# A two-layer token mixer on one core: the full-width matrix products of a slot put together, the expert sum reordered, the middle loop written out

## The chip, the core and the metric

One core of one Trainium2 chip runs the whole program. The metric is device time in microseconds of one execution, the median of three. TensorE (PE, with its weight loads PEld), VectorE (DVE), ScalarE (ACT), GpSimd (POOL) and the queue engine SyncE (SP) each run their own program in order and wait for each other on semaphores.

## The reference

The input is x of 32 images, 128 channels, 32 x 32 pixels. Two layers are applied; each adds a convolution-like and a feed-forward-like part to x.

```python
# layer 0
x = x + rnn(_ln_c(x))     # per pixel, in order of pixels, batch 32:
#   inp = z - tanh(z), z = BN(x) @ w_in.T + b_in           (128 -> 256)
#   h   = tanh(inp @ w_ih.T + b_ih + b_hh + h @ w_hh.T)    (512 wide, 1024 steps)
#   out = h @ w_out.T + b_out                              (512 -> 128)
t = t + moe(_ln_t(t))     # 8 experts of 128 x 128 with biases; softmax router, the 2 best, weights summing to 1
# layer 1
x = x + conv(_ln_c(x))    # per image row, in order of rows: relu(conv9(x_row + last_row) + bias), 9 taps, 128 x 128
t = t + rnn2(_ln_t(t))    # y = sigmoid(BN(t @ W.T) + y @ V.T), 128 wide, 1024 steps, batch 32
```

`_ln_c` and `_ln_t` normalise each pixel over its 128 channels. Everything is float32.

## The kernel before

The program has three stages. The first loads x, normalises it and gathers the statistics of layer 0's batch norm. The middle stage does layer 0 and the convolution of layer 1, the last stage is the second recurrence. The change touches the middle stage only.

The middle stage is a pipeline of 270 slots (`slot`, one on each of the four engines). A slot takes a group of 4 steps x 32 images = 128 tokens through each part, each part `LAG` slots behind: `z` (the product into `bZ`, ScalarE's tanh `TH`, VectorE's `INP`), `rnn` 1 slot later (four recurrence steps), `moe` 2 later (output product `WOUT` into `bM`, tokens `TC`, transpose and router t1 into `bT`, gate on VectorE, split `TCH`/`TCL` on GpSimd, six expert products), `put` 3 later (the gate-weighted sum of the experts, its normalisation, transposes back), `conv` 11 later (27 tap products for two groups, 14 in the slot s=1 and 13 in the slot s=0 after it), `ln` 13 and `wx` 14 later (normalised tokens of layer 1 stored for the last stage, and the statistics of their product with `FWT`). Slots 14 to 253 have all parts.

`run` writes the slots in pairs (s = 0, 1); equal pairs become one hardware loop (`Fori`), where slot numbers are register values: two loops, of 3 pairs (slots 4 to 9) and of 120 pairs (slots 14 to 253). The others are written out.

The order on each engine is written by hand; nothing else schedules it. `step(t)` is one step of the recurrence:

- TensorE (line 872): waits for `H` of the step before (`h_sb`), 16 products with `WHH` (line 880), then 8 products with `WIH` for the next step (`inputs`, line 868). Float32 products leave two records each, so 32 and 16. All of them write 32 partitions of a bank: four run side by side, one in each group of 32 columns of the array.
- ScalarE (line 518): tanh of the bank into `HTOK` (line 521), then copies the biases `BG` into the bank (line 510).
- VectorE (line 654): `state(t)` transposes `HTOK` into `H` (line 658).

Between the steps TensorE's slot does, in this order: step 0; output product `WOUT` (line 901, 32 records) and the expert biases `GTX` x `EB4` onto `bT` (line 907, 8 records); step 1; `wx` (line 917, 8) and `z` (line 925, 16); step 2, at its end; then full-width work, t1 (line 934) and the convolution taps (line 957); step 3, which ends with `inputs(0)` for the next slot; then full-width work again: six expert products (line 950) and four transposes, t5, t2, t3 (lines 982, 985, 986) and t4 (line 994). All but the full-width ones write 32 columns each.

VectorE's slot: H of step 0; statistics of the `ln` tokens (lines 667, 669); `TC` (line 676); experts 0 and 1, H of step 1, experts 2 to 5 (lines 688, 690, two accumulators `ACC`, which ScalarE has filled with t1's tokens and the expert biases at line 528, and `ACC2`); `LTOK` (line 702); `INP` (line 707); H of step 2; statistics of wx (line 714, every second slot); experts 6 and 7; the sum `ACC` + `ACC2` (line 719); statistics of the sum and of t1 (lines 722 to 729); the normalised sum `XLT` (line 732); the router's logits (line 736), H of step 3, the gate chain (lines 739 to 764).

ScalarE also copies the results of the transposes into `X`, `CI` and `LC` (lines 551, 553, 563) at a slot's end and applies the relu of the convolution (`Y`, line 540) after step 2. GpSimd gathers `XIN` (line 409), makes the operands of the convolution, the inverse square roots (lines 451 to 472), and adds `Y` to `X` (`T3C`, line 478).

Of the kernel before, what the change touches and what calls it, by code (L numbers as in the profile page):

```python
# [13 lines left out]
STEPS = 4  # L14
# [6 lines left out]
NE = 8  # L21
# [25 lines left out]
def metaformer(nc, x, w_inT, b_in, w_ihT, b_ih, w_hhT, b_hh, w_outT, b_out, gamma0, beta0,  # L47
# [8 lines left out]
    with ctx:  # L56
# [159 lines left out]
        def run(body):  # L216

            def over(eng):
                for p0, n in SEGS:
                    def pair(p, base):  # L220
                        for s in (0, 1):
                            body(p * 2 + s, s, stages_in(base + s), stages_in(base + s + 1))
                    if n == 1:
                        pair(p0, 2 * p0)
                    else:
                        with eng.Fori(p0, p0 + n) as p:
                            pair(p, 2 * p0)
            return over
# [118 lines left out]
        def _(pool):  # L347
# [82 lines left out]
            def slot(i, s, on, nxt):  # L430
# [15 lines left out]
                if "z" in nxt:  # L446
                    wait_first(pool, z_ps, i, pool_waits)
                    gather(i + 1, 1 - s)
# [9 lines left out]
                if "moe" in on:  # L458
# [3 lines left out]
                    nc.gpsimd.tensor_tensor(TCL[:, :], TC[:, :], TCH[:, :], ALU.subtract).then_inc(tcl_ready, 1)  # L462
                if "put" in on:
# [9 lines left out]
                if "conv" in on and not first:  # L473
# [4 lines left out]
                    nc.gpsimd.tensor_tensor(t3, here, Y[:, bass.ds(b0, 2 * IMGS), :], ALU.add).then_inc(t3c_ready, 1)  # L478
                    wait_first(pool, t3c_ready, (q >> 1) + 1, pool_waits)
# [10 lines left out]
        def _(act):  # L490
# [24 lines left out]
            def slot(i, s, on, nxt):  # L515
# [9 lines left out]
                if "put" in on:  # L525
                    act.wait_ge(acc_ps, n + 1)
                    act.wait_ge(t23_ps, n)
                    nc.scalar.copy(ACC[:, :], bT[:, 0:C]).then_inc(acc_sb, 1)  # L528
# [8 lines left out]
                step(2)  # L537
                if "conv" in on and (s + LAG["conv"]) % 2 == 1:
# [4 lines left out]
                if "moe" in on:  # L543
                    step(3)
                    act.wait_ge(mx_ready, o + 1)
                    nc.scalar.activation(EX[:, :], MX[:, 0:1], ACT.Exp, scale=-1.0, bias=MX[:, 1:2]).then_inc(e_ready, 1)
                else:
                    step(3)
# [36 lines left out]
        def _(dve):  # L585
# [65 lines left out]
            def slot(i, s, on, nxt):  # L651
# [8 lines left out]

                state(0)
                if is_late(i) and i == LATE:
                    nc.vector.bn_aggr(MV4[:, :], WXS[:, 0:EARLY, :].rearrange("p t s -> p (t s)"))
                if "ln" in on:
                    tok = tokens_at(s, on)
                    dve.wait_ge(t4_ps, l + 1)
                    nc.vector.bn_stats(ST3[:, :], tok).then_inc(st3, 1)
                    wait_first(dve, st3, l + 1, dve_waits)
                    nc.vector.bn_aggr(MV3[:, :], ST3[:, :]).then_inc(mv3_ready, 1)  # L669
                if "moe" in on:  # L670
# [9 lines left out]
                def experts(es):  # L680

                    for e in es:
                        src = EPS_BANKS[e // 4][:, (e % 4) * C:(e % 4 + 1) * C]
                        acc = (ACC, ACC2)[e % 2]
                        if e >= 2:
                            dve.wait_ge(comb, NE * n + e - 1)
                        if e == 1:
                            ins = nc.vector.tensor_scalar(ACC2[:, :], src, GR[:, 1:2], None, ALU.mult)
                        else:
                            ins = nc.vector.scalar_tensor_tensor(acc[:, :], src, GR[:, e:e + 1], acc[:, :], ALU.mult, ALU.add)  # L690
                        ins.then_inc(comb, 1)

                if "put" in on:
                    dve.wait_ge(acc_sb, n + 1)
                    dve.wait_ge(moe_ps, n + 1)
                    experts(range(0, 2))
                state(1)
                if "put" in on:
                    experts(range(2, 6))
                if "ln" in on:  # L700
                    dve.wait_ge(r3_ready, l + 1)
                    nc.vector.tensor_scalar(LTOK[:, :], tok, MV3[:, 0:1], R3[:, 0:1],  # L702
                                            ALU.subtract, ALU.mult).then_inc(l_tok, 1)
                if "z" in on:
# [5 lines left out]
                    last.then_inc(inp_ready, 1)  # L710
                state(2)
                if "wx" in on and s != LAG["wx"] % 2:
# [3 lines left out]
                if "put" in on:  # L716
                    experts(range(6, NE))
                    dve.wait_ge(comb, NE * n + NE)
                    nc.vector.tensor_tensor(ACC[:, :], ACC[:, :], ACC2[:, :], ALU.add).then_inc(comb_done, 1)
# [5 lines left out]
                if "moe" in on:  # L725
# [3 lines left out]
                    nc.vector.bn_aggr(MV1[:, :], ST1[:, :]).then_inc(mv1_ready, 1)  # L729
                if "put" in on:  # L730
# [3 lines left out]
                if "moe" in on:  # L734
# [5 lines left out]
                    state(3)  # L740
# [25 lines left out]
                else:  # L766
                    state(3)
# [39 lines left out]
        def _(pe):  # L807
# [49 lines left out]
            def slot(i, s, on, nxt):  # L857
# [14 lines left out]
                def step(t):  # L872
# [13 lines left out]
                    if t == STEPS - 1 and "z" in on:  # L886
                        pe.wait_ge(inp_ready, i + 1)
                        inputs(0, s)
# [3 lines left out]
                if "moe" in on:  # L892
# [6 lines left out]
                    for k in range(KH):  # L899
                        for m in groups:  # L900
                            last = mm(bM[m, 0:TOK], WOUT[:, k, m], H[:, s, k, :, :].rearrange("p s b -> p (s b)"),  # L901
                                      start=(k == 0), stop=(k == KH - 1), skip_group_check=True)
                    last.then_inc(o_ps, 1)
                if "put" in on:
                    pe.wait_ge(gt_sb, n + 1)
                    for m in groups:
                        last = mm(bT[m, 0:C], GTX[:, m], EB4[:, :], start=False, stop=True, skip_group_check=True)
                    last.then_inc(acc_ps, 1)
                step(1)
                if "wx" in on:  # L910
                    if "z" in on:
# [182 lines left out]
```

## Time and profile before

| | |
|---|---|
| median of 3 runs | 3781.1 us (3779.41 to 3782.17) |
| profiled execution | 3777.97 us, span 3775.8 us |
| granted clock of TensorE over the span | 0.992 |
| PE / PEld busy | 3625.4 us (96%) / 3032.2 us (80%) |
| DVE / ACT / POOL busy | 2469.8 (65%) / 1494.8 (40%) / 1357.8 us (36%) |
| DMA queue of instructions | 161 packets, 2.64 MB |
| shortest transfer, lt_rows<-LC, issue to landing | 1.6 us |

The span falls into the first stage (about 150 us), the middle stage (to about 3120 us) and the last. Busy times are unions of the records of an engine; products overlap, so a busy TensorE is not one at its peak, and the distance from one start to the next tells more than a duration. In the timeline a row is a merged run of equal instructions; what stands in brackets at its end is the idle time of the engine before it, and what ended it.

### The profile page before, as it was taken

The numbers are of one execution on the slowest core, as the hardware profiler recorded it, in microseconds if no ns is written. First come the engines' busy times: TensorE is split into PE (matmuls) and PEld (weight loads), VectorE is DVE, ScalarE is ACT, GpSimd is POOL, SyncE is SP. The second block draws the span as 40 slices with busy tenths as digits, with TensorE's granted clock in tenths as the row PEclk, the third lists the DMA queues.
The fourth block names the chain that finished last, engine by engine and source line by source line (L and its number), as shares of the span: only waits on it lengthen the run. The fifth ranks groups of instructions, "written<-read, shape, count | busy, mean of one in ns | idle before, by whom it ended". The sixth has DMA issues, their size and how long they took to land. (4 is left out here: it accounts for less than half of the span.)

```text
span 3775.8 us, 224561 instructions
## 1 busy us (share of the span) xinstructions
PE 3625.4 (96%) x88978; PEld 3032.2 (80%) x88978; DVE 2469.8 (65%) x10716; ACT 1494.8 (40%) x5317; POOL 1357.8 (36%) x3151
## 2 busy tenths in 40 slices
PE   6799999999999999999999999999999999989987
PEld 5679988889999889898899898898998985444444
DVE  8777777777777777777777777777777772111111
ACT  8633333333333333333343333333333332333332
POOL 6434444444444444444444444444444441000000
PEclk8899999999999999999999999999999999999999
DMA  5100000000000000000000000000000001121112
GB/s 173 54 8 12 12 11 11 11 11 12 11 11 11 11 11 12 11 11 11 11 11 12 11 11 11 11 12 11 11 11 11 11 14 32 53 76 53 53 51 61
DMA packets 219010, 90.06 MB, mean 24 GB/s; under 512 B 139952, under 2 KB 205904, under 8 KB 218704
## 3 DMA queue, kind: packets, MB, share of 16 engines
q1 hardware_dynamic: 218832, 87.28, 8.9%
q8 instruction: 161, 2.64, 0.3%
q14 instruction: 17, 0.14, 0.0%
HBM read 53.70 MB, written 33.55 MB: 23 GB/s over the span
## 5 line engine op out<-in xcount | busy, mean ns | idle before, releaser
L880 PE MATMUL bank<-WHH,H 128*32 128x128 f32 x32768 | 1098.7, 275 | 7.8 <-DVE H L658 7.8
L880 PEld LDWEIGHTS bank<-WHH,H 128*32 128x32 f32 x32768 | 853.7, 110 | 122.2 <-issue 40.9
L868 PE MATMUL bank<-WIH,INP 128*32 128x128 f32 x16384 | 635.8, 273 | 1.5 <-DVE INP L707 1.5
L521 ACT ACTIVATE HTOK<-bank 128x128 f32<-128x128 f32 x1024 | 285.0, 278 | 702.7 <-PE bank L880 685.6
L690 DVE SCALAR_TENSOR_TENSOR ACC<-bank,GR,ACC 128x128 f32<-128x128 f32 x1792 | 514.9, 336 | 1.1 <-ACT ACC L528 0.7
L868 PEld LDWEIGHTS bank<-WIH,INP 128*32 128x32 f32 x16384 | 468.9, 110 | 1.9 <-DVE INP L707 1.8
L1037 PEld LDWEIGHTS bank<-Y,VT 128*32 128x32 f32 x8192 | 162.2, 108 | 319.7 <-ACT Y L576 311.4
L790 DVE TENSOR_SCALAR bank<-INP,SH 128x512 f32<-128x512 f32 x66 | 49.6, 754 | 506.2 <-ACT Y L576 506.2
L576 ACT ACTIVATE Y<-bank 128x32 f32<-128x32 f32 x1024 | 203.0, 198 | 417.1 <-PE bank L1037 417.1
L658 DVE STREAM_TRANSPOSE H<-HTOK 128x128 f32<-128x128 f32 x1024 | 315.0, 308 | 65.0 <-issue 37.4
L1045 PE MATMUL bank<-INP 128*32 128x512 bf16 (+1 forms) x4096 | 349.9, 345 | 3.0 <-issue 3.0
L957 PE MATMUL bank<-CCH,CWL 128*128 128x256 f32 x1152 | 349.6, 303 | 2.2 <-DVE LTOK L702 2.2
L957 PE MATMUL bank<-CCH,CWH 128*128 128x256 f32 x1152 | 349.6, 303 | 1.5 <-DVE LTOK L702 1.5
L957 PE MATMUL bank<-CCL,CWH 128*128 128x256 f32 x1152 | 338.8, 294 | 0.0
L1037 PE MATMUL bank<-Y,VT 128*32 128x32 f32 x8192 | 276.4, 207 | 57.6 <-issue 4.5
L465 POOL TENSOR_SCALAR V<-MV 128x1 f32<-128x1 f32 x256 | 56.7, 221 | 760.2 <-DVE MV L724 760.2
L510 ACT COPY bank<-BG 128x128 f32<-128x128 f32 x1026 | 278.3, 271 | 38.5 <-PE bank L848 5.8
L901 PE MATMUL bank<-H,WOUT 128*32 128x128 f32 x8192 | 270.6, 273 | 0.8 <-ACT LC L563 0.8
L1021 PE MATMUL bank<-XR,ACC 128*32 128x64 f32 x4032 | 267.4, 354 | 3.0 <-issue 3.0
L451 POOL TENSOR_SCALAR V<-MV 128x1 f32<-128x1 f32 x256 | 56.8, 222 | 479.5 <-DVE MV L669 479.4
L950 PE MATMUL bank<-EWH,TCH 128*128 128x512 f32 x512 | 229.0, 447 | 0.0
L901 PEld LDWEIGHTS bank<-H,WOUT 128*32 128x32 f32 x8192 | 226.1, 110 | 1.3 <-issue 1.0
(157 smaller groups left out, 7035.9 us busy)
## 6 DMA issues: line engine op xcount, KB each, us to landing
CI<-in_x SPq DMA_DIRECT2D x64, 256.0 KB, 2.6
XR<-in_x SPq DMA_DIRECT2D x32, 512.0 KB, 4.7
lt_rows<-LC SPq DMA_DIRECT2D x256, 64.0 KB, 1.6
XR<-lt_rows SPq DMA_DIRECT2D x32, 512.0 KB, 3.8
out<-X SPq DMA_DIRECT2D x8, 2048.0 KB, 10.0
WHH<-in_w_hhT SPq DMA_DIRECT2D x1, 1024.0 KB
X<-in_conv_w SPq DMA_DIRECT2D x1, 576.0 KB
WIH<-in_w_ihT SPq DMA_DIRECT2D x1, 512.0 KB
```

Source lines behind the costliest of these rows:

```text
L510: nc.scalar.copy(bPRE[t % 2][:, 0:128], BG[:, :]).then_inc(bias_ready, 1)
L521: nc.scalar.activation(HTOK[:, :], bPRE[t % 2][:, 0:128], ACT.Tanh).then_inc(tanh_done, 1)
L658: nc.vector.transpose(H[:, 1 - s, :, t, :], HTOK[:, :].rearrange("p (k i) -> p k i", k=KH)).then_inc(h_sb, 1)
L690: ins = nc.vector.scalar_tensor_tensor(acc[:, :], src, GR[:, e:e + 1], acc[:, :], ALU.mult, ALU.add)
L868: mm(pre[B * j:B * j + B, 0:128].rearrange("p (k i) -> p k i", k=KH), INP[:, par, k, t * B:(t + 1) * B], of_group(WIH[:, k, :], j), start= ...
L880: last = mm(bPRE[t % 2][B * j:B * j + B, 0:128].rearrange("p (k i) -> p k i", k=KH), H[:, ph, k, pt, :], of_group(WHH[:, k, :], j), start= ...
L901: last = mm(bM[m, 0:TOK], WOUT[:, k, m], H[:, s, k, :, :].rearrange("p s b -> p (s b)"), start=(k == 0), stop=(k == KH - 1), skip_group_ch ...
L950: return mm(EPS_BANKS[h][:, :], tok[:, :], w4[:, 512 * h:512 * h + 512], start=(k == 0), stop=(k == 2))
L957: last = mm(bC[:, 0:2 * TOK].rearrange("p (b w) -> p b w", w=WW), w4[:, at * C:(at + 1) * C], tok[:, half, :, at:at + WW], start=(k == 0), ...
L1021: last = mm(bank[h][m, at:at + PIECE * B].rearrange("p (w b) -> p w b", b=B), FWST[:, m], src, start=False, stop=True, skip_group_check=True)
L1037: last = mm(bank[w // 16][m, (w % 16) * B:(w % 16 + 1) * B], VT[:, m], YS[:, (w - 1) % WW, :], start=False, stop=True, skip_group_check=True)
L1045: mm(bank[6][m, 0:WARM if piece is None else WARM_PIECE], ZERO[:, m], ZERO[:, 0:WARM if piece is None else WARM_PIECE], start=True, stop=True)
```

## The change

On TensorE the output product is split: three quarters stay after step 0, the last quarter (`output(KH - 1, KH)`) goes after step 1. `wx` and the expert biases move from after steps 1 and 0 to after step 2, with `inputs(0)` behind them. `wx` now waits for `INP` of its own slot (`inp_ready` at i + 1 instead of i). Step 3 comes next, and then t1, the taps, the experts and the transposes stand in one run. t1 waits for `comb_done` of its slot instead of `acc_sb`, and the experts no longer wait for it. The fourth transpose waits for the first or the second half of `T3C`.

On VectorE the experts are summed one after the other in the one accumulator `ACC2`, and `bT` (tokens and expert biases) is added last, straight from its bank. They are spread over the slot in a new order; H of step 3 stands ahead of `XLT`. On ScalarE the copy of `bT` into `ACC` is gone, and the relu comes after step 3. On GpSimd the gather of `XIN` moves behind `TCH`/`TCL`, and `T3C` is made in two halves. In `run` the loop is replaced by written-out pairs on all four engines.

```diff
@@ -220,11 +220,8 @@
...
                             body(p * 2 + s, s, stages_in(base + s), stages_in(base + s + 1))
-                    if n == 1:
-                        pair(p0, 2 * p0)
-                    else:
-                        with eng.Fori(p0, p0 + n) as p:
-                            pair(p, 2 * p0)
+                    for p in range(p0, p0 + n):
+                        pair(p, 2 * p)
             return over
@@ -443,9 +440,6 @@
...
                     operands(q >> 1, b0, row, 0)
-                if "z" in nxt:
-                    wait_first(pool, z_ps, i, pool_waits)
-                    gather(i + 1, 1 - s)
                 if "ln" in on:
@@ -460,6 +454,9 @@
...
                     nc.gpsimd.tensor_tensor(TCL[:, :], TC[:, :], TCH[:, :], ALU.subtract).then_inc(tcl_ready, 1)
+                if "z" in nxt:
+                    wait_first(pool, z_ps, i, pool_waits)
+                    gather(i + 1, 1 - s)
                 if "put" in on:
@@ -475,8 +472,11 @@
...
                     t3 = T3C[:, :].rearrange("p (b w) -> p b w", w=WW)
-                    nc.gpsimd.tensor_tensor(t3, here, Y[:, bass.ds(b0, 2 * IMGS), :], ALU.add).then_inc(t3c_ready, 1)
-                    wait_first(pool, t3c_ready, (q >> 1) + 1, pool_waits)
+                    for k in range(2):
+                        nc.gpsimd.tensor_tensor(t3[:, k * IMGS:(k + 1) * IMGS, :],
+                                                X[:, bass.ds(b0 + k * IMGS, IMGS), bass.ds(row * WW, WW)],
+                                                Y[:, bass.ds(b0 + k * IMGS, IMGS), :], ALU.add).then_inc(t3c_ready, 1)
+                    wait_first(pool, t3c_ready, q + 1, pool_waits)
                     nc.gpsimd.tensor_copy(here, t3).then_inc(x3_ready, 1)
@@ -522,10 +522,6 @@
...
                 step(0)
-                if "put" in on:
-                    act.wait_ge(acc_ps, n + 1)
-                    act.wait_ge(t23_ps, n)
-                    nc.scalar.copy(ACC[:, :], bT[:, 0:C]).then_inc(acc_sb, 1)
                 step(1)
@@ -535,17 +531,15 @@
...
                 step(2)
+                step(3)
                 if "conv" in on and (s + LAG["conv"]) % 2 == 1:
...
                 if "moe" in on:
-                    step(3)
                     act.wait_ge(mx_ready, o + 1)
                     nc.scalar.activation(EX[:, :], MX[:, 0:1], ACT.Exp, scale=-1.0, bias=MX[:, 1:2]).then_inc(e_ready, 1)
-                else:
-                    step(3)
                 if "put" in on:
@@ -658,6 +652,16 @@
...
 
+                def expert(e):
+
+                    src = EPS_BANKS[e // 4][:, (e % 4) * C:(e % 4 + 1) * C]
+                    if e == 0:
+                        ins = nc.vector.tensor_scalar(ACC2[:, :], src, GR[:, 0:1], None, ALU.mult)
+                    else:
+                        dve.wait_ge(comb, NE * n + e)
+                        ins = nc.vector.scalar_tensor_tensor(ACC2[:, :], src, GR[:, e:e + 1], ACC2[:, :], ALU.mult, ALU.add)
+                    ins.then_inc(comb, 1)
+
                 state(0)
@@ -665,8 +669,16 @@
...
                     nc.vector.bn_stats(ST3[:, :], tok).then_inc(st3, 1)
+                if "put" in on:
+                    dve.wait_ge(moe_ps, n + 1)
+                    expert(0)
+                if "ln" in on:
                     wait_first(dve, st3, l + 1, dve_waits)
                     nc.vector.bn_aggr(MV3[:, :], ST3[:, :]).then_inc(mv3_ready, 1)
+                if "put" in on:
+                    for e in range(1, 4):
+                        expert(e)
+                state(1)
                 if "moe" in on:
@@ -677,30 +689,14 @@
...
 
-                def experts(es):
-
-                    for e in es:
-                        src = EPS_BANKS[e // 4][:, (e % 4) * C:(e % 4 + 1) * C]
-                        acc = (ACC, ACC2)[e % 2]
-                        if e >= 2:
-                            dve.wait_ge(comb, NE * n + e - 1)
-                        if e == 1:
-                            ins = nc.vector.tensor_scalar(ACC2[:, :], src, GR[:, 1:2], None, ALU.mult)
-                        else:
-                            ins = nc.vector.scalar_tensor_tensor(acc[:, :], src, GR[:, e:e + 1], acc[:, :], ALU.mult, ALU.add)
-                        ins.then_inc(comb, 1)
-
-                if "put" in on:
-                    dve.wait_ge(acc_sb, n + 1)
-                    dve.wait_ge(moe_ps, n + 1)
-                    experts(range(0, 2))
-                state(1)
-                if "put" in on:
-                    experts(range(2, 6))
+                if "put" in on:
+                    expert(4)
                 if "ln" in on:
...
                                             ALU.subtract, ALU.mult).then_inc(l_tok, 1)
+                if "put" in on:
+                    expert(5)
                 if "z" in on:
@@ -708,15 +704,20 @@
...
                     last.then_inc(inp_ready, 1)
+                if "put" in on:
+                    expert(6)
                 state(2)
+                if "put" in on:
+                    expert(7)
                 if "wx" in on and s != LAG["wx"] % 2:
...
                 if "put" in on:
-                    experts(range(6, NE))
                     dve.wait_ge(comb, NE * n + NE)
-                    nc.vector.tensor_tensor(ACC[:, :], ACC[:, :], ACC2[:, :], ALU.add).then_inc(comb_done, 1)
+                    dve.wait_ge(acc_ps, n + 1)
+                    dve.wait_ge(t23_ps, n)
+                    nc.vector.tensor_tensor(ACC[:, :], ACC2[:, :], bT[:, 0:C], ALU.add).then_inc(comb_done, 1)
                 if "put" in on:
@@ -727,6 +728,7 @@
...
                     nc.vector.bn_aggr(MV1[:, :], ST1[:, :]).then_inc(mv1_ready, 1)
+                state(3)
                 if "put" in on:
@@ -737,7 +739,6 @@
...
                     nc.vector.max(MX[:, :], LG[:, :]).then_inc(mx_ready, 1)
-                    state(3)
                     wait_first(dve, mx_ready, o + 1, dve_waits)
@@ -763,8 +764,6 @@
...
                     dve.wait_ge(gr_ready, o + 1)
-                else:
-                    state(3)
 
@@ -883,9 +882,13 @@
...
                         inputs(t + 1, 1 - s)
-                    if t == STEPS - 1 and "z" in on:
-                        pe.wait_ge(inp_ready, i + 1)
-                        inputs(0, s)
+                def output(a, b):
+
+                    for k in range(a, b):
+                        for m in groups:
+                            last = mm(bM[m, 0:TOK], WOUT[:, k, m], H[:, s, k, :, :].rearrange("p s b -> p (s b)"),
+                                      start=(k == 0), stop=(k == KH - 1), skip_group_check=True)
+                    return last
 
@@ -896,27 +899,10 @@
...
                             pe.wait_ge(lc_sb, l)
-                    for k in range(KH):
-                        for m in groups:
-                            last = mm(bM[m, 0:TOK], WOUT[:, k, m], H[:, s, k, :, :].rearrange("p s b -> p (s b)"),
-                                      start=(k == 0), stop=(k == KH - 1), skip_group_check=True)
-                    last.then_inc(o_ps, 1)
-                if "put" in on:
-                    pe.wait_ge(gt_sb, n + 1)
-                    for m in groups:
-                        last = mm(bT[m, 0:C], GTX[:, m], EB4[:, :], start=False, stop=True, skip_group_check=True)
-                    last.then_inc(acc_ps, 1)
+                    output(0, KH - 1)
                 step(1)
-                if "wx" in on:
-                    if "z" in on:
-                        pe.wait_ge(inp_ready, i)
-                    pe.wait_ge(wxs, w >> 1)
-                    pe.wait_ge(lc_sb, w + 1)
-                    half = TOK * ((s + LAG["wx"]) % 2)
-                    for m in groups:
-                        last = mm(bZ[m, 256 + half:256 + half + TOK], FWT[:, m], LC[:, 1 - s, :], start=True, stop=True,
-                                  skip_group_check=True)
-                    last.then_inc(wx_ps, 1)
+                if "moe" in on:
+                    output(KH - 1, KH).then_inc(o_ps, 1)
                 if "z" in on:
@@ -926,10 +912,29 @@
...
                 step(2)
+                if "wx" in on:
+                    if "z" in on:
+                        pe.wait_ge(inp_ready, i + 1)
+                    pe.wait_ge(wxs, w >> 1)
+                    pe.wait_ge(lc_sb, w + 1)
+                    half = TOK * ((s + LAG["wx"]) % 2)
+                    for m in groups:
+                        last = mm(bZ[m, 256 + half:256 + half + TOK], FWT[:, m], LC[:, 1 - s, :], start=True, stop=True,
+                                  skip_group_check=True)
+                    last.then_inc(wx_ps, 1)
+                if "put" in on:
+                    pe.wait_ge(gt_sb, n + 1)
+                    for m in groups:
+                        last = mm(bT[m, 0:C], GTX[:, m], EB4[:, :], start=False, stop=True, skip_group_check=True)
+                    last.then_inc(acc_ps, 1)
+                if "z" in on:
+                    pe.wait_ge(inp_ready, i + 1)
+                    inputs(0, s)
+                step(3)
                 if "moe" in on:
...
                     if "put" in on:
-                        pe.wait_ge(acc_sb, n + 1)
+                        pe.wait_ge(comb_done, n + 1)
 
@@ -967,10 +972,7 @@
...
                     taps(1, split)
-                step(3)
                 if "moe" in on:
-                    if "put" in on:
-                        pe.wait_ge(comb_done, n + 1)
                     pe.wait_ge(tcl_ready, o + 1)
@@ -987,7 +989,7 @@
...
                         keep_warm(4)
-                    pe.wait_ge(t3c_ready, ((l + 1) >> 1) + 1)
+                    pe.wait_ge(t3c_ready, l + 2)
                     if "put" not in nxt:
```

## Rows read from the trace of the kernel before

**Rows 1.** Windows, one slot (s=0): length, then busy us (records) by engine, clock.
```profile
core 0: us, PE busy (x) PEld busy (x) DVE busy (x) ACT busy (x) POOL busy (x), PEclk, DMA share, GB/s
...
1484.01:1495.56 11.55, 11.55 (x283) 10.32 (x282) 8.69 (x41) 4.78 (x16) 4.22 (x10) 1.00 0.02 6
```

**Rows 2.** Timeline, TensorE, one slot (s=1): start us, us, engine, line, operation, records [idle].
```profile
1495.55 0.81 PEld L880 LDWEIGHTS bank<-WHH,H 128*32 128x32 f32 x32 [0.17 <-issue]
...
1496.45 0.62 PE L868 MATMUL bank<-WIH,INP 128*32 128x128 f32 x16
...
1496.89 1.06 PE L901 MATMUL bank<-H,WOUT 128*32 128x128 f32 x32
...
1497.76 0.40 PE L907 MATMUL bank<-EB,GTX 128*32 128x128 f32 x8
...
1500.82 0.62 PE L868 MATMUL bank<-WIH,INP 128*32 128x128 f32 x16
...
1501.37 0.50 PE L934 MATMUL bank<-IDRW,TC 128*128 128x136 f32 x2
...
1501.62 0.36 PE L957 MATMUL bank<-CCH,CWH 128*128 128x256 f32 x1
...
1503.38 0.28 PE L957 MATMUL bank<-CCL,CWH 128*128 128x256 f32 x1
...
1503.59 1.08 PE L880 MATMUL bank<-WHH,H 128*32 128x128 f32 x32
...
1505.04 0.50 PE L950 MATMUL bank<-EWH,TCH 128*128 128x512 f32 x1
...
1505.37 0.40 PE L950 MATMUL bank<-EWL,TCH 128*128 128x512 f32 x1
...
1506.54 0.27 PE L982 MATMUL bank<-IDRW,LTOK 128*128 128x128 f32 x1
...
1507.07 0.81 PEld L880 LDWEIGHTS bank<-WHH,H 128*32 128x32 f32 x32 [0.17 <-issue]
```

**Rows 3.** Timeline, VectorE, the same slot.
```profile
1497.01 0.31 DVE L658 STREAM_TRANSPOSE H<-HTOK 128x128 f32<-128x128 f32 x1
...
1498.65 0.45 DVE L676 SCALAR_TENSOR_TENSOR TC<-bank,BOUT,XR 128x128 f32<-128x128 f32 x1 [0.81 <-PE bank L901]
...
1499.02 0.34 DVE L690 SCALAR_TENSOR_TENSOR ACC<-bank,GR,ACC 128x128 f32<-128x128 f32 x1
...
1500.90 0.41 DVE L702 TENSOR_SCALAR LTOK<-bank,MV,R 128x128 f32<-128x128 f32 x1
...
1501.22 0.60 DVE L707 SCALAR_TENSOR_TENSOR INP<-bank,ZB,TH 128x128 f32<-128x128 f32 x2
...
1502.28 0.59 DVE L690 SCALAR_TENSOR_TENSOR ACC<-bank,GR,ACC 128x128 f32<-128x128 f32 x2
...
1502.90 0.29 DVE L719 TENSOR_TENSOR ACC<-ACC 128x128 f32<-128x128 f32 x1
```

**Rows 4.** Timeline, the next slot (s=0), behind the loop's branch.
```profile
1509.04 0.31 DVE L658 STREAM_TRANSPOSE H<-HTOK 128x128 f32<-128x128 f32 x1 [0.32 <-issue]
...
1511.26 0.30 DVE L658 STREAM_TRANSPOSE H<-HTOK 128x128 f32<-128x128 f32 x1
...
1511.62 0.81 PEld L880 LDWEIGHTS bank<-WHH,H 128*32 128x32 f32 x32 [0.24 <-DVE H L658]
```

**Rows 5.** Timeline, a slot outside the loops, early in the stage.
```profile
166.83 0.40 PE L907 MATMUL bank<-EB,GTX 128*32 128x128 f32 x8
...
167.08 0.45 DVE L676 SCALAR_TENSOR_TENSOR TC<-bank,BOUT,XR 128x128 f32<-128x128 f32 x1 [0.55 <-PE bank L901]
...
168.36 0.62 PE L925 MATMUL bank<-XIN,WINS 128*32 128x128 f32 x16
...
169.05 0.63 ACT L534 ACTIVATE TH<-bank,ZB 128x128 f32<-128x128 f32 x2 [0.29 <-PE bank L925]
...
169.72 0.60 DVE L707 SCALAR_TENSOR_TENSOR INP<-bank,ZB,TH 128x128 f32<-128x128 f32 x2
```

## The prediction

> **What bounds the kernel now.** I read the windows first: in a slot of the middle stage TensorE is busy for the whole of it, 11.55 of 11.55 us, at the full granted clock (1.00, the 2.4 GHz level) [rows 1]. Busy only says that products follow each other closely, so next came TensorE's timeline, from start to start. It has two kinds of products: of 32 columns (four groups of columns side by side: the recurrence, its inputs, the output product, the expert biases) and full-width ones (transposes, convolution taps, experts). In the slot that begins at 1495.56 (call its start T; s=1, 14 taps; the first load is at 1495.55, its product 0.01 later), taken from start to start [rows 2]: 32 records of 32 columns cost 0.89 (WHH) or 0.87 (WOUT), so 0.027 a record; 16 cost 0.44; 8 cost 0.22. But the 16 records before the first transpose take 0.55 (1500.82 to 1501.37), 0.11 to 0.12 more, and the first full product in a group has a long first step too: 0.33 for the first expert product against 1.17 / 5 = 0.234 for each of the five after it. On the way back the last tap takes 0.21 (1503.38 to 1503.59) against 1.76 / 13 = 0.135 for the others, 0.08 more. So a change of width costs about 0.12 going in, 0.10 in the first product where that is an expert product, and 0.08 to 0.09 coming out. There are four changes in a slot: in before t1, out after the taps, in before the experts, out at the slot's end. The rest of a slot is plain work, and waits are rare: the only one that the timeline shows is WHH for H at step 2 of the other slot, 1511.62, which starts 0.06 after its H is written (1511.26 + 0.30) and costs 0.17 [rows 4]; that is why the s=0 slot is 11.55 long though it has one tap (0.13) less.
>
> **The new order with no wait at all.** From T: WHH 0.89, WIH 0.44, three quarters of WOUT 0.66, so step 1 at T+1.99; then 0.88 + 0.43 + WOUT's last quarter 0.22 + Z 0.44, so step 2 at T+3.96; 0.87 + 0.43 + wx 0.22 + biases 0.22 + inputs(0) 0.43, so step 3 at T+6.13; 0.88 + 0.12 (going in) + t1 0.25, taps 1.97 less the 0.08 of coming out = 1.89, so the experts at T+9.27; 6 x 0.234 = 1.40, then 1506.54 to 1507.07 = 0.53 for the four transposes with the last way out. Sum 11.20 for s=1, and 11.07 for s=0; mean 11.135 against (11.55 + 11.51) / 2 = 11.53, 11.51 being 1507.07 less 1495.56 [rows 1, 2]. Of these 0.395 us, 0.12 + 0.10 + 0.09 = 0.31 are the two changes of width that go, and 0.085 the step-2 wait (0.17 in every second slot). What is queued on the other engines decides how much of it is kept.
>
> **The steps of the recurrence.** WHH of one step must wait for tanh and the transpose into H. From the end of a WHH (the next WIH's start, 1496.45) to H's start is 0.56, H takes 0.31 and WHH follows 0.06 later [rows 2 to 4]: 0.93. The new order leaves 1.10, 1.09 and 1.30 between WHH's end and the next step, so none waits if VectorE is free. After step 0 it is: in the s=1 slot H comes at T+1.45 (1497.01), done at T+1.76, wanted at T+1.93. Behind it VectorE now has ST3's statistics, expert 0, the aggregate and experts 1 to 3 ahead of the next H. They are serial now, each on the one before: a dependent operation follows 0.37 after (two experts and the sum: 1502.28 to 1502.90 = 0.62 = 0.25 + 0.37) [rows 3], where two accumulators gave 0.25. H to expert 1 about 0.85, two more at 0.37 and 0.26 for the last: H of step 1 not before T+1.45 + 1.85 = T+3.30. Its own chain gives T+1.99 + 0.88 + 0.56 = T+3.43. So the serial sum is hidden, by 0.1. I cost it at nothing.
>
> **Where a new wait stands.** wx is moved behind step 2, and its wait is raised from INP of the slot before to INP of this slot. Queued behind it on TensorE are the biases, inputs(0), step 3 and all full-width work: everything. Z starts at T+3.52, wx is wanted 0.44 + 0.87 + 0.43 = 1.74 after Z's start. INP is limited twice. (a) By tanh: from Z's start to TH 0.69, to INP 0.67 more, 0.60 for INP, 0.06 to TensorE: 2.02 [rows 4, 5], 0.28 late. (b) By VectorE's queue: TC starts once WOUT is done, 0.25 after the start of the product behind it in a slot outside the loops (166.83 to 167.08) [rows 5]; here the product behind it is Z. Then TC to the next operation 0.37, expert 4 to LTOK 0.25, LTOK to expert 5 0.32, expert 5 to INP 0.25, INP 0.60, 0.06: 2.10 [rows 3], 0.36 late. I take 0.34 to 0.35: (b), with the spacings at their smaller readings. After it nothing else is late: comb_done, which t1 now waits for, comes at about T+6.9 (H of step 2 after expert 6, then expert 7, the statistics of wx, the sum), t1 is at T+7.5; the taps end at about T+9.5, from there to T3C's half by ScalarE's relu and GpSimd's add is some 1.4 to 1.5 us, experts and three transposes cover 1.75. Moving X's gather behind TCH/TCL on GpSimd brings R3 to LTOK in time and delays nobody: XIN is read a slot later. The removed copy of ACC frees ScalarE, which has room. Cover gone, each of these costs what it is late, every second slot for T3C.
>
> **What the written-out loop does.** With slots as constants the arithmetic on registers goes. It matters in one place: in the loops TC starts 0.89 after the product behind WOUT (1497.76 to 1498.65), outside them 0.25 [rows 2, 3, 5]. This 0.64 is now directly in front of INP; without it (b) would be 2.74. VectorE's H after the loop's branch (1509.04, T+1.97, with 0.32 of idle time) also becomes the T+1.45 of the other slot. On TensorE itself the branch costs nothing that I can see: the s=0 slot after it starts at 1507.07 with the same 0.17 of "issue" as the slot at 1495.55, which has no branch ahead of it [rows 2]. The price is fetching: the whole execution fetched 2.64 MB of instructions (the page's part on DMA queues), and it can only have been for what is written out, above all the last stage on TensorE, whose waits are ScalarE's. I cost it at nothing; rival 4 is what it costs if that is wrong.
>
> The Trainium skill (Runtime: NRT & Kernel Launch, Instruction fetch mechanics) says that a taken branch whose target has left the instruction window stops the engine for a fetch, and that straight code is streamed ahead of the engine. By that rule 120 branches fewer would be a gain of their own on TensorE. The trace disagrees for TensorE: equal idle time with and without the branch. The sum stays as it is.
>
> **Sum.** With 0.34 of waiting a slot is 11.135 + 0.34 = 11.475, 0.055 less than now; in the 242 slots 14 to 255, -13 us. In the 14 slots after them no Z and no such wait: -0.4 each at most, -5 us. The slots before 14 are bound by the gate chain on VectorE, where I expect nothing. -18 us on the profiled execution's 3777.97 (its span 3775.8 and 2.2 around it): 3760. The median of the runs is 3.1 above it: forecast 3763 us.
>
> **Rivals.**
> 1. The wait for INP is small or absent, since VectorE's spacings are shorter than in the loops or TensorE's gap is longer. At (a) alone, 0.28: 0.06 more a slot, -15 us: 3748. With no wait at all: -0.395 x 242 - 5 = -101: 3680. For it: outside the loops VectorE was quicker in every place that I saw. Against it: 0.69 + 0.67 + 0.60 are three operations that no order changes.
> 2. Slower: H of step 0 comes late, as in the s=0 slot now. ScalarE's three copies stand ahead of the first tanh, and VectorE's gate chain ahead of H. At T+1.97, H is written at T+2.28 and step 1 is at T+2.34 in place of T+1.99: 0.35 more, and since Z, TC and INP all move with it, the wait at wx stays whole. In every second slot +0.175 a slot on average: +42 - 18 = +24, 3805; in all, 3848. It decides from about T+1.61 on, and outweighs the gain from 0.055 us a slot. For it: rows 4. Against it: the idle time there is "issue", which goes with the branch.
> 3. TC stays at 0.89 although the loop is written out: 0.64 more each slot, +155 us: 3918. Rows 5 speak against it directly.
> 4. Fetching instructions stops an engine now and then. A stop as long as the shortest transfer on the page, 1.6 us from issue to landing, once in eight slots would be 30 x 1.6 = +48 us: 3811. Against it: the last stage runs so already.
> That the forecast's gain is halved or doubled by 0.05 us a slot is in its own range, 3740 to 3785.
>
> **Chances.** Forecast 0.50; rival 1 0.24 (two thirds of it near 3748, one third lower); rival 2 0.17; rivals 3 and 4 and anything else that is slower 0.09. The range 3690 to 3805 leaves out the lowest part of rival 1 and the upper part of the others. What a measurement can tell is 0.2%, 7.6 us: faster than 3773.5 holds most of the forecast's share (0.36 of 0.50) and all of rival 1: 0.60; within it 0.16; slower 0.24.
>
> **What would show it.** TensorE's timeline should have two changes of width a slot, with about 11.1 of plain work; PEld at the wx line idle about 0.3 us a slot, ended by VectorE's INP; no wait at WHH of steps 1 to 3; TC 0.25 after Z's start; H of step 0 at T+1.5 in both kinds of slot; the ACC sum before t1. A slot of 11.1 would show rival 1, idle time ahead of step 1 rival 2, TC late rival 3, idle time called "issue" on any engine rival 4. A slot longer than 11.53, or none shorter in spite of no wait at wx, makes the forecast wrong.

## The result: 1.6% slower

| | before | after |
|---|---|---|
| median | 3781.64 us | 3841.7 us |
| ratio | | 1.016 (1.0142 to 1.0178) |
| span of the profiled execution | 3775.8 us | 3841.3 us |
| end of the middle stage (its last transpose) | 3149.5 us | 3220.9 us |
| a slot, s=1 / s=0, by TensorE's starts (median of 17) | 11.51 / 11.57 us | 12.21 / 11.43 us |

I had forecast 3763 us, faster. The middle stage is 71.4 us longer and the last stage 5.9 us shorter. A pair of slots went from 23.08 to 23.64: 0.56 x 120 pairs = 67 us, so nearly all of it is in the two kinds of slot, and it is one of them that lost: the s=0 slot is as long as I had forecast (11.07 + 0.34 = 11.41), the s=1 slot is 0.67 over its 11.54.

TensorE is no longer always busy. The windows of the kernel after (length; busy us and records of PE, PEld, DVE, ACT, POOL; clock, DMA share, GB/s), and the page's line on instruction fetches; [rows 1] had no idle time:

```profile
1000.00:2000.00 1000.00, 968.38 (x23886) 876.31 (x23875) 780.31 (x3259) 345.89 (x1228) 432.47 (x1017) 1.00 0.07 15
...
q8 instruction: 698, 11.44, 1.2%
```

The clock is still 1.00. The waits of the same 1000 us, some 85 slots (who waited for whom: us in total, times, longest):

```profile
PEld bank L922 <- DVE INP L703: 37.6, 85, 0.6
PEld bank L879 <- DVE H L652: 28.1, 43, 0.7
PE bank L879 <- DVE H L652: 16.5, 38, 0.5
PEld bank L939 <- issue: 16.9, 85, 0.2
...
PE bank L922 <- DVE INP L703: 14.7, 84, 0.3
```

Two lines answer to the change. wx (L922) waits for INP in all 85 slots: the wait that I had forecast. WHH (L879) waits for H in 43, every second one: a wait that I had put down as a rival. Of the changes of width, seen as "issue" ahead of t1 (L939), one way in a slot is left.

First the forecast wait. TensorE, VectorE and the weight loads in the s=1 slot that starts at 1505.51 (start, us, engine, line, operation):

```profile
1509.69 0.62 PE L911 MATMUL bank<-XIN,WINS 128*32 128x128 f32 x16
...
1509.94 0.45 DVE L688 SCALAR_TENSOR_TENSOR TC<-bank,BOUT,XR 128x128 f32<-128x128 f32 x1
...
1511.14 0.60 DVE L703 SCALAR_TENSOR_TENSOR INP<-bank,ZB,TH 128x128 f32<-128x128 f32 x2
...
1511.80 0.16 PEld L922 LDWEIGHTS bank<-LC,FWT 128*32 128x32 f32 x8 [0.45 <-DVE INP L703]
```

TC is 0.25 after Z, no longer the 0.89 of [rows 3]; INP is 1.45 after Z, and wx 2.11 after it (the median is 2.10), where it was wanted at 1.74. Now the other wait, at step 1, in the s=1 slot at 1505.51 and in the s=0 slot at 1517.73:

```profile
1506.66 0.28 ACT L521 ACTIVATE HTOK<-bank 128x128 f32<-128x128 f32 x1 [0.41 <-PE bank L879]
...
1507.59 0.30 DVE L765 STREAM_TRANSPOSE GTX<-GQ 128x128 f32<-128x128 f32 x1
...
1507.82 0.26 DVE L652 STREAM_TRANSPOSE H<-HTOK 128x128 f32<-128x128 f32 x1
...
1508.13 0.81 PEld L879 LDWEIGHTS bank<-WHH,H 128*32 128x32 f32 x32 [0.72 <-DVE H L652]
...
1518.65 0.30 DVE L765 STREAM_TRANSPOSE GTX<-GQ 128x128 f32<-128x128 f32 x1
...
1518.88 0.28 ACT L521 ACTIVATE HTOK<-bank 128x128 f32<-128x128 f32 x1 [0.41 <-PE bank L879]
...
1519.26 0.31 DVE L652 STREAM_TRANSPOSE H<-HTOK 128x128 f32<-128x128 f32 x1 [0.31 <-ACT HTOK L521]
```

ScalarE's tanh is done 1.43 after the slot's start in both. In the second slot VectorE is idle and waits for it; in the first H is queued behind the gate chain's last operation, which ends at T+2.38. So step 1 starts at T+2.62 instead of T+1.99: 0.63 lost. The gate chain of an s=0 slot starts where it did (logits 1.57 before the slot's end, 1503.94 against 1505.51; 1.59 in the kernel before, 1517.05 against 1518.64), and ends 1.0 later. Here is why, VectorE's gate operations beside GpSimd's:

```profile
1504.47 0.88 POOL L476 TENSOR_TENSOR T3C<-X,Y 128x128 f32<-128x128 f32 x2 [0.57 <-ACT Y L537]
...
1504.92 0.46 DVE L746 CAST IXF<-IX 128x8 f32<-128x8 uint32 x1
...
1505.52 0.40 POOL L480 COPY X<-T3C 128x256 f32<-128x256 f32 x1 [0.17 <-POOL T3C L476]
1505.66 0.26 DVE L751 TENSOR_TENSOR G<-EX,G 128x1 f32<-128x1 f32 x1
...
1506.35 0.73 POOL L420 TENSOR_TENSOR CI<-CI,Y 128x256 f32<-128x256 f32 x1 [0.44 <-ACT CI L547]
...
1506.49 0.62 DVE L758 TENSOR_TENSOR GP<-GA,GB 128x8 f32<-128x8 f32 x1
...
1507.25 0.40 POOL L422 CAST CCH<-CI 128x256 fp32r<-128x256 f32 x1 [0.17 <-POOL CI L420]
1507.25 0.43 DVE L762 TENSOR_SCALAR GR<-GP,R 128x8 f32<-128x8 f32 x1
```

Each of these four VectorE operations has 8 elements or fewer and ends within 0.03 of the end of a GpSimd operation: IXF at 1505.38 (T3C 1505.35), G at 1505.92 (the copy 1505.92), GP at 1507.11 (CI 1507.08), GR at 1507.68 (CCH 1507.65). In the slot after, where GpSimd does nothing beside them, they take 0.17, 0.16, 0.17 and 0.22. The sum of the excess is 0.29 + 0.10 + 0.45 + 0.21 = 1.05, the lengthening of the chain. The time is booked as busy time of VectorE, so no list of waits shows it.

The Trainium skill (SBUF — State Buffer, Who interferes with whom) states this: VectorE and GpSimd share one pair of ports to SBUF under an exclusive lock. A VectorE operation with two SBUF inputs contends with a GpSimd operation that reads SBUF, a copy, cast or tensor-scalar contends when it runs in a two-port mode, and there the one that issues first keeps the pair for its whole length. G and GP have two SBUF inputs, IXF is a cast and GR a tensor-scalar, and the ends of all four agree with it; in which mode IXF and GR ran no trace shows.

### The profile page after: what moved, and what is told of

Same layout as the page of the kernel before. It is cut to its first block and busy times, and to the rows that moved or that the text cites. A ratio compares the mean times of both kernels' runs of the same rounds, so it can differ in the third digit from the quotient of the medians.

```text
span 3841.3 us, 208151 instructions
## 1 busy us (share of the span) xinstructions
PE 3596.2 (94%) x88978; PEld 3021.8 (79%) x88978; DVE 2610.4 (68%) x10716; ACT 1373.5 (36%) x5061; POOL 1402.3 (37%) x3279
## 3 DMA queue, kind: packets, MB, share of 16 engines
q8 instruction: 698, 11.44, 1.2%
q14 instruction: 177, 1.45, 0.1%
## 5 line engine op out<-in xcount | busy, mean ns | idle before, releaser
L879 PE MATMUL bank<-WHH,H 128*32 128x128 f32 x32768 | 1094.8, 274 | 60.8 <-DVE H L652 60.3
L879 PEld LDWEIGHTS bank<-WHH,H 128*32 128x32 f32 x32768 | 884.2, 110 | 140.9 <-DVE H L652 97.1
L662 DVE SCALAR_TENSOR_TENSOR ACC<-bank,GR,ACC 128x128 f32<-128x128 f32 x1792 | 611.3, 341 | 19.5 <-issue 0.4
L652 DVE STREAM_TRANSPOSE H<-HTOK 128x128 f32<-128x128 f32 x1024 | 301.5, 294 | 48.7 <-ACT HTOK L521 47.1
L889 PE MATMUL bank<-H,WOUT 128*32 128x128 f32 x8192 | 317.8, 273 | 2.9 <-ACT CI L547 2.1
L889 PEld LDWEIGHTS bank<-H,WOUT 128*32 128x32 f32 x8192 | 233.9, 110 | 5.1 <-issue 5.0
L962 PEld LDWEIGHTS bank<-CCH,CWL 128*128 128x128 f32 x1152 | 221.2, 192 | 2.2 <-DVE LTOK L696 1.4
```

The source lines that it names most:

```text
L652: nc.vector.transpose(H[:, 1 - s, :, t, :], HTOK[:, :].rearrange("p (k i) -> p k i", k=KH)).then_inc(h_sb, 1)
L662: ins = nc.vector.scalar_tensor_tensor(ACC2[:, :], src, GR[:, e:e + 1], ACC2[:, :], ALU.mult, ALU.add)
L879: last = mm(bPRE[t % 2][B * j:B * j + B, 0:128].rearrange("p (k i) -> p k i", k=KH), H[:, ph, k, pt, :], of_group(WHH[:, k, :], j), start= ...
L962: last = mm(bC[:, 0:2 * TOK].rearrange("p (b w) -> p b w", w=WW), w4[:, at * C:(at + 1) * C], tok[:, half, :, at:at + WW], start=(k == 0), ...
```

## The experiments

Each ratio is to the kernel before, executed again beside the experiment.

**The loops put back** into the changed kernel.

```diff
-                    for p in range(p0, p0 + n):
-                        pair(p, 2 * p)
+                    if n == 1:
+                        pair(p0, 2 * p0)
+                    else:
+                        with eng.Fori(p0, p0 + n) as p:
+                            pair(p, 2 * p0)
```

> The changed kernel with the two hardware loops back, nothing else. Theory A (the two new waits of the changed kernel are wx's for INP, 0.35 us a slot, and step 1's for H in the s=1 slot, 0.64; the written-out loop helped): TC is issued 0.6 late again, and stands directly ahead of INP, so wx waits 0.4 to 0.6 more in each of 240 slots: 3940 to 3990 us. Rival F (fetching the written-out code is what made the change slow): faster than 3842, near 3780 if it was all of it.

4031.63 us, 1.0654 (1.0623 to 1.0685), 190 us more than with the loops written out, more than I had expected. Rival F is out. TensorE's waits in its 1000 us, those called "issue" of 0.2 each left out, and VectorE where TC is late:

```profile
PEld bank L925 <- issue: 102.1, 80, 1.3
PE bank L925 <- DVE INP L706: 83.0, 80, 1.1
PEld bank L999 <- POOL T3C L479: 17.0, 40, 0.4
```

```profile
1501.78 0.31 DVE L655 STREAM_TRANSPOSE H<-HTOK 128x128 f32<-128x128 f32 x1
1502.78 0.46 DVE L691 SCALAR_TENSOR_TENSOR TC<-bank,BOUT,XR 128x128 f32<-128x128 f32 x1 [0.69 <-PE bank L892]
```

wx now starts 2.95 after Z (s=1) in place of 2.10: 0.64 by TC, and 0.2 more between the end of INP and wx, which I put down to the waits on registers in front of it. I had expected 0.4 to 0.6.

The 190 us are not this wait alone. The fourth transpose now waits for T3C, 0.42 in every second slot. And the wait for H is gone: there is none in the list, and in the s=1 slot that starts at 1511.07 step 1 is at T+1.99. The rows of that slot's start:

```profile
1510.31 0.86 POOL L479 TENSOR_TENSOR T3C<-X,Y 128x128 f32 x2 [1.23 <-ACT Y L540]
...
1510.74 0.46 DVE L755 TENSOR_SCALAR GA<-IOTA,IXF,G 128x8 f32<-128x8 f32 x1
...
1511.07 1.08 PE L882 MATMUL bank<-WHH,H 128*32 128x128 f32 x32
...
1512.57 0.73 POOL L423 TENSOR_TENSOR CI<-CI,Y  x1 [0.78 <-ACT CI L550]
...
1513.06 1.06 PE L882 MATMUL bank<-WHH,H 128*32 128x128 f32 x32
```

With registers in it CI starts at T+1.50, behind the gate chain, and not at T+0.84. Only GA is held up by much here: 0.46 for 0.29, ending 0.03 after T3C. So the slots are 12.39 (s=1: 0.85 more at wx, 0.63 less at step 1) and 12.71 (s=0: 0.87 and 0.42 more), a pair 1.46 longer than in the changed kernel: 175 us, and 6.6 us are in the last stage. The lateness of H needs the written-out loop as well as the new order.

**GpSimd's convolution operations made small**: CI, CCH, CCL, T3C and the copy to X work on one column of a row in place of 32 (part of the convolution is left out).

```diff
-                nc.gpsimd.tensor_tensor(ci, ci, Y[:, bass.ds(b0, 2 * IMGS), :], ALU.add).then_inc(ci_sum, 1)
+                nc.gpsimd.tensor_tensor(ci[:, :, 0:1], ci[:, :, 0:1], Y[:, bass.ds(b0, 2 * IMGS), 0:1], ALU.add).then_inc(ci_sum, 1)
...
```

> The changed kernel with GpSimd's five large operations of the convolution (CI, CCH, CCL, T3C, the copy to X) on one column of the row in place of 32, so that part of the convolution's operands and sums is left out. Theory A1 (VectorE's small gate operations with SBUF operands wait for a GpSimd operation to end; 1.0 us in each s=0 slot's gate chain, which makes H of step 0 late in the s=1 slot): IXF, GP and GR take 0.17, 0.17, 0.22 again, H of step 0 at T+1.5 in both slots, the s=1 slot 11.6 in place of 12.2: 3842 - 0.64 x 120 = 3765 (3750 to 3780). Rival B (the gate chain is late in itself, since t1 moved behind step 3): the step 1 wait stays, 3825 or more.

3762.39 us, 0.9943 (0.9921 to 0.9966): 79 us less than the changed kernel, and its slots are 11.56 and 11.43. The gate operations in both kernels, grouped over 1000 us (busy us, mean ns); after:

```profile
L758 DVE TENSOR_TENSOR GP<-GA,GB 128x8 f32<-128x8 f32 x84 | 31.1, 370 | 2.9
L762 DVE TENSOR_SCALAR GR<-GP,R 128x8 f32<-128x8 f32 x84 | 26.5, 315 | 0.0
...
L746 DVE CAST IXF<-IX 128x8 f32<-128x8 uint32 x84 | 25.2, 300 | 4.9 <-DVE IX L743 0.7
```

and with the small operations, with the two waits that are left on TensorE's loads:

```profile
L762 DVE TENSOR_SCALAR GR<-GP,R 128x8 f32<-128x8 f32 x87 | 19.6, 225 | 0.0
...
L746 DVE CAST IXF<-IX 128x8 f32<-128x8 uint32 x87 | 15.0, 173 | 5.1 <-DVE IX L743 0.7
L758 DVE TENSOR_TENSOR GP<-GA,GB 128x8 f32<-128x8 f32 x86 | 14.5, 168 | 2.9
...
PEld bank L922 <- DVE INP L703: 38.3, 87, 0.6
...
PEld bank L879 <- DVE H L652: 0.3, 1, 0.3
```

The wait for H is gone (0.3 us in 1000), the one for INP is untouched. Rival B is out. The kernel without the contention runs in the 3763 us that I had forecast for the change. That it comes so close is in part luck: its span is 15.1 us under that of the kernel before, where I had forecast 18, and 5.5 of the 15.1 us are in the last stage, of which the forecast expected nothing.

**H of step 0 ahead of the gate chain's tail**: GP, GR and GQ in the next slot behind H of step 0, expert 3 and GTX behind H of step 1.

```diff
                 state(0)
+                if "put" in on:
+                    dve.wait_ge(gate, 5 * n + 5)
+                    nc.vector.tensor_tensor(GP[:, :], GA[:, :], GB[:, :], ALU.add).then_inc(g_ready, 1)
...
-                    for e in range(1, 4):
+                    for e in range(1, 3):
                         expert(e)
                 state(1)
+                if "put" in on:
+                    expert(3)
...
+                    nc.vector.transpose(GTX[:, :], GQ[:, :, :].rearrange("p q e -> p (q e)")).then_inc(gt_sb, 1)
```

> The changed kernel with the last four gate operations (GP, GR, GQ, GTX) moved into the next slot on VectorE, behind H of step 0, GTX behind H of step 1 and expert 3. Theory A (step 1 waits only because H of step 0 is queued behind the gate chain): no wait at step 1, -0.64 in the s=1 slots, -77 us; the three operations (0.45 us) and the later experts now stand ahead of TC and INP, which may cost up to 0.3 a slot at wx: 3765 to 3835. Rival (tanh of step 0 is what is late, ScalarE's copies being ahead of it): step 1 still waits, 3842 or more.

3834.17 us, 1.0132 (1.0103 to 1.0161). Step 1 is at T+1.99 in both slots, so the tanh was not late. But wx starts 2.41 after Z, 0.31 later than in the changed kernel, in every slot (11.86 and 11.74): what had delayed every second slot now stands ahead of TC and delays all. The wait moved.

**The expert biases ahead of wx** on TensorE (the two blocks exchanged).

> The changed kernel with the expert biases ahead of wx on TensorE. Theory A (wx waits 0.35 us for INP in every slot and all behind it with it): 8 records, 0.22 us, now run under that wait: -0.22 x 242 = -53 us, 3789. Rival (the wait is covered by something else that is late at step 3 or t1): under 10 us gained.

3791.54 us, 1.0022 (1.001 to 1.0033), 50 us less than the changed kernel. Both slots are 0.22 shorter (11.99 and 11.21): wx was the bound, and 8 records fit under its wait.

**The kernel before, with its loops written out.**

> The kernel before with its two loops written out, nothing else. Theory A: TensorE's only wait there, 0.17 at step 2 of each s=0 slot, comes from VectorE being held up by the loop's branch and by TC's late issue; both go, -0.17 x 120 = -20 us, 3763; the 190 us that the written-out loop is worth in the changed order (the run with loops) are not there, because TC is not ahead of a wait. Rival F (fetching costs): slower than 3783.

3751.64 us, 0.9917 (0.9901 to 0.9934): 31 us faster. The s=0 slot goes from 11.57 to 11.39, step 2 in it from T+4.54 to T+4.39, and the s=1 slot stays at 11.51: 0.18 x 120 = 22 us. Some 6 us are in the last stage (below). So of the change's two halves the written-out loop alone gains 31 us. The new order costs 90 us with the loops written out (3841.7 against 3751.6) and 248 us with the loops kept.

The contention is there already. In the s=1 slot that starts at 1483.89:

```profile
1484.72 0.73 POOL L420 TENSOR_TENSOR CI<-CI,Y 128x256 f32<-128x256 f32 x1 [1.33 <-ACT CI L550]
1484.73 0.74 DVE L758 TENSOR_SCALAR GR<-GP,R 128x8 f32<-128x8 f32 x1
...
1486.31 1.06 PE L877 MATMUL bank<-WHH,H 128*32 128x128 f32 x32
```

CI starts at T+0.83, and GR lasts 0.74 in place of 0.22. But in the old order step 1 starts at T+2.42, with all of WOUT and the biases ahead of it, and H is in time. The new order wants it at T+1.99.

**GpSimd's convolution operands behind R3**, where VectorE works mostly from PSUM.

```diff
+                if "ln" in on:
...
+                    nc.gpsimd.tensor_tensor(R3[:, :], V3[:, :], NHALF[:, 0:1], ALU.pow).then_inc(r3_ready, 1)
                 if "conv" in on and first and not (is_late(i) and q >> 1 > LATE_PAIR):
...
                     operands(q >> 1, b0, row, 0)
-                if "ln" in on:
...
-                    nc.gpsimd.tensor_tensor(R3[:, :], V3[:, :], NHALF[:, 0:1], ALU.pow).then_inc(r3_ready, 1)
```

> The changed kernel, all of its work, with GpSimd's convolution operands (CI, CCH, CCL) moved behind R3, out of the gate chain's way; T3C and the copy to X stay in it. Theory A1 (VectorE's SBUF operations wait for GpSimd's): IXF still takes 0.46, GP and GR 0.17 and 0.22 again, so the gate chain ends 0.65 earlier in s=0 slots and H of step 0 is in time or 0.05 late: -0.6 x 120 = -70 us, 3770. Rival B (the gate chain is late in itself): 3830 or more.

3774.04 us, 0.9975 (0.9965 to 0.9986), with the whole of the work: 68 us less than the changed kernel by one moved block. **With the biases first as well:**

> The run before with the expert biases ahead of wx as well. Theory A: the two waits stand in different places and the gains add, -70 and -50: 3720, faster than the kernel before by 1.6%. Rival (with one wait gone the next one takes its place, the gate chain or the sum ahead of t1): 3745 or more.

3722.2 us, 0.9837 (0.982 to 0.9853). The gains add up: 68 and 52. The gate chain of this kernel, an s=0 slot:

```profile
1519.86 0.45 DVE L746 CAST IXF<-IX 128x8 f32<-128x8 uint32 x1
...
1520.59 0.26 DVE L751 TENSOR_TENSOR G<-EX,G 128x1 f32<-128x1 f32 x1
...
1521.42 0.17 DVE L758 TENSOR_TENSOR GP<-GA,GB 128x8 f32<-128x8 f32 x1
...
1521.73 0.23 DVE L762 TENSOR_SCALAR GR<-GP,R 128x8 f32<-128x8 f32 x1
```

IXF and G still wait for T3C and the copy, which were not moved; GP and GR do not. That is enough for H to be in time.

**And INP ahead of expert 5** on VectorE.

```diff
-                if "put" in on:
-                    expert(5)
                 if "z" in on:
                     dve.wait_ge(th_ready, i + 1)
...
                 if "put" in on:
+                    expert(5)
+                state(2)
+                if "put" in on:
                     expert(6)
-                state(2)
-                if "put" in on:
-                    expert(7)
...
                 if "put" in on:
+                    expert(7)
...
```

> The run with the operands later and the biases first, with INP moved ahead of expert 5 on VectorE (expert 5, H of step 2, expert 6, expert 7 behind it). Theory A (what wx waits for is VectorE's queue, which puts INP 1.43 to 1.46 after Z's start, where tanh alone would allow 1.36): the wait falls by 0.07 to 0.10 a slot, -17 to -24 us, 3700. Rival (INP is bound by tanh, or the serial experts behind it make the sum late for t1): within 5 us of 3722 or slower.

3712.6 us, 0.9816 (0.9803 to 0.9829), the fastest version. Z, INP and wx in it:

```profile
1509.98 0.62 PE L910 MATMUL bank<-XIN,WINS 128*32 128x128 f32 x16
...
1511.33 0.61 DVE L701 SCALAR_TENSOR_TENSOR INP<-bank,ZB,TH 128x128 f32<-128x128 f32 x2
...
1511.99 0.43 PE L926 MATMUL bank<-LC,FWT 128*32 128x128 f32 x8
1512.26 0.65 PE L866 MATMUL bank<-WIH,INP 128*32 128x128 f32 x16
```

wx is 2.01 after Z, the limit by tanh, 0.09 earlier than by VectorE's queue. The gain is 9.6 us where I expected 17 to 24. With the biases first wx is wanted 1.96 after Z, so 0.09 of a wait of 0.14 has gone, but the slots are only 0.07 (s=1) and 0.04 (s=0) shorter, 13 us over all slots by the profile. Part of the 0.09 is lost again behind wx: inputs(0) starts 0.27 after it, where it was 0.24 with the biases first alone, and t1 1.01 after step 3 in place of 0.99. Why is open.

## Why the prediction was wrong

- *Plain work, 11.20 and 11.07 a slot, with two changes of width less.* Right. The s=0 slot is 11.43, which is 11.07 and the wait of 0.36.
- *A new wait at wx, 0.34 a slot, by (b).* Right: (b) gave 2.10 from Z to wx, and 2.10 was measured. (a) gave 2.02, and 2.01 was measured once the queue was shortened. The experiments with the biases first and with INP first moved it as worked out.
- *TC at 0.25 with the loop written out.* Right in the changed kernel. With the loops in the changed order wx is 0.85 later, where my rival 3 priced TC alone at 0.64 (155 us); the 190 us measured also hold T3C's wait, which is new, and H's, which is gone.
- *The branch costs nothing, fetching costs nothing.* 11.44 MB were fetched instead of 2.64 and no wait that matters came of it. But the loop was not free in the kernel before: I took the 0.17 at step 2 for a thing that the new order removed; writing out the loop alone removes it.
- *"After step 0 it is"*, that is, VectorE is free for H at T+1.45. **This step failed.** I took H's time from the s=1 slot of the kernel before [rows 3] and carried it over, without following the gate chain of the slot before to its end in the new order with what runs beside it. It is rival 2 in effect (H of step 0 late in every second slot), with another mechanism and another price. I had it from ScalarE's copies, the loop's branch and a gate chain of its usual length, and put it in the s=0 slots, at 0.35; it is VectorE's gate chain stretched by 1.05 beside GpSimd's operations, so that H is written at T+2.57 and not T+1.76, in the s=1 slots, at 0.63. 0.63 x 120 = 76 us on 3763 is 3839, and 3841.7 was measured.
- *What made the contention, and what made it cost.* Edits that I costed at nothing. The taps now end a slot's full-width work later, so relu, T3C and the copy to X come later: relu starts 1.72 before the slot's end (1503.79), 3.18 before (1515.46 against 1518.64). T3C and the copy then fall on IXF and G. And with the loop written out CI starts at T+0.84 (1506.35) instead of T+1.87 (1497.43 against 1495.56), 0.14 ahead of GP; the kernel before with its loops written out has it at T+0.83, the changed one with its loops at T+1.50. The third edit is the split of WOUT with the biases moved away: it takes 0.43 out of the slack that had hidden such a delay (step 1 at T+1.99, not T+2.42). In the kernel before none of GpSimd's large operations meets one of the four, so its rows show no such lengthening.
- *The slots before 14: nothing.* They lost some 6 us (nine slots from the first t1: 100.3 us against 94.5). TensorE's waits there are for H; what else is in the 6 us I did not trace.

## What to carry to other kernels

When work is moved on one engine, lay the rows of VectorE and GpSimd side by side in the new order, and ask of each small operation on the critical queue which large one may run beside it; an operation of eight elements can last as long as the large one, and it is booked as busy. A block that is off the critical path can be moved to where the other engine reads from PSUM. Here moving it away was worth 68 us, and moving the victim, which only passed the delay on, 8. Waits on registers are cheap until the waiting operation stands ahead of the bound: measure the issue time of each in the order that it will have.

## What the runs showed of the hardware that I had not expected

- VectorE's IXF (8 elements) took 0.46 for 0.17, GP 0.62 for 0.17 and GR 0.43 for 0.22 beside a GpSimd operation, each ending 0.03 after it. GA and GB (8 elements also, with a per-partition scalar in SBUF) kept their 0.28 and 0.29 in the changed kernel, where GB starts 0.19 ahead of CI; GA is not exempt, as its 0.46 beside T3C in the run with the loops shows.
- A product's change between 32 columns and full width costs 0.12 going in and 0.08 to 0.09 coming out, and the forecast of a slot's plain work built on it was right to 0.02: 12.21 is 11.20 + 0.36 + 0.63 and 0.02 more.
- The last stage, whose code is the same in all kernels, took 626.3 and 627.1 us in the two profiled executions of kernels with the loops (before, and the changed one with loops) and 619.8 to 620.8 in the eight without. What the loops leave behind that costs 6 us there stays open; it was not tried.
